# A decoder in one launch: the FP4 feed-forward stage with its quantisation operands in PSUM

## The chip, the cores and the metric

The kernel runs on 1 core of one Trainium2 chip. The metric is the time of one execution on the device in microseconds (us), from a run without the profiler where a median is given. Engines are named as in the profile: PE is the matrix engine (PEld its weight loads), DVE the vector engine, ACT the scalar engine, POOL the GpSimd engine, SP the engine that issues the DMAs. PSUM is the memory that PE writes, in banks of 512 float32 columns; SBUF is the large on-chip memory.

## The reference

Six residual sublayers act on x of 64 sequences by 128 tokens by 128 features. Only the last, a feed-forward layer with FP4 quantisation, is touched. Cut to it:

```python
def fp4_quant_dequant(x):                    # blocks of 16 along the last dim
    scale = max(max(|x|, block) / 6.0, 1e-12)
    idx = searchsorted([0.25, 0.75, 1.25, 1.75, 2.5, 3.5, 5.0], |x / scale|)
    return [0, 0.5, 1, 1.5, 2, 3, 4, 6][idx] * sign(x) * scale
def fp4_linear(x, w):
    return einsum('bsk,nk->bsn', fp4_quant_dequant(x), fp4_quant_dequant(w))
xn = layernorm(x)                            # no gain, no bias
h = silu(fp4_linear(xn, w_gate)) * fp4_linear(xn, w_up)      # 352 columns
x = x + fp4_linear(h, w_down)
```

Rounding to the grid is done by arithmetic: v = x / scale, "power" is v with only its exponent bits kept, "magic" is max(power, 1) times a constant, and (v + magic) - magic is v rounded to the step that its exponent allows.

## The kernel before, in words

The stages run one after the other with a barrier between them; each engine has its own program, written by hand as a loop over steps b, and semaphores order the engines. The last stage, `stage_fp4_ffn`, first quantises its three weight matrices in `fp4_weights` (on DVE alone, one after the other) and then handles one sequence of 128 tokens per step, 64 in all, in a software pipeline:

- DVE: the layer norm's statistics (`norm_statistics`, `norm_moments`) and its application (`norm_apply`) of sequence b+4, the seven quantisation steps of the normalised input x of b+3 (`fp4_step` on buffers `fx`, 128 columns) taken in turn with the seven of the hidden h of b (`fh`, 352 columns), the residual sum of b-2 (L2407), and the product of gate and up of b+1 (`product`, L2403, writes `h`).
- POOL: the rounding of both (`fp4_round`: `rounded`, then `q`) and the two small operations of the norm's rstd.
- PE: `up(b + 2)` transposes the quantised x into the bank `pm`, then multiplies by the gate weights into `pg` and by the up weights into `pu`, both double buffered; `down(b - 1)` transposes the quantised h into the bank `ph` and multiplies by the down weights into `py`.
- ACT: copies the transposed x out (`copy_xT`), applies silu to `pg` (`gate`, writes `gated`), copies the transposed h out (`copy_hT`).

All buffers of the quantisations lie in SBUF before. In the trace, names carry the stage's letter: g for the loop, h_w for the weights. Each engine takes its instructions in the order written; a wait holds up everything behind it on that engine. POOL has no PSUM operand in either kernel.

Of the kernel before, what the change touches and what calls it, by code (L numbers as in the profile page):

```python
# [32 lines left out]
GI = 352  # L33
GI_TILES = [(0, 128), (128, 128), (256, GI - 256)]
QB = 16
# [2172 lines left out]
FP4_STEPS = 7  # L2208
# [3 lines left out]
class Fp4Buffers:  # L2212


    def __init__(self, mem, name, n):
        nb = n // QB
        self.amax = mem.sbuf(f"{name}_amax", [128, nb])
        self.scale = mem.sbuf(f"{name}_scale", [128, 2, nb])
        self.rscale = mem.sbuf(f"{name}_rscale", [128, nb])
        self.v = mem.sbuf(f"{name}_v", [128, n])  # L2220
        self.power = mem.sbuf(f"{name}_power", [128, n])
# [4 lines left out]
        self.steps = mem.sem(f"{name}_steps")  # L2226
        self.round_done = mem.sem(f"{name}_round_done")
        self.q_done = mem.sem(f"{name}_q_done")
# [10 lines left out]
def fp4_step(dve, f, x, b, p, k):  # L2239


    if k == 0:
        if due(b - 1):
            dve.wait_ge(f.q_done, b - 1)
        op = dve.tensor_reduce(f.amax[:], blocks(x), AX.X, ALU.max, apply_absolute_value=True)
    else:
        dve.wait_ge(f.steps, FP4_STEPS * b + k)
    if k == 1:
        op = dve.tensor_scalar(f.scale[:, p], f.amax[:], 1.0 / 6.0, 1e-12, ALU.mult, ALU.max)
    if k == 2:  # L2250
        op = dve.reciprocal(f.rscale[:], f.scale[:, p])
    if k == 3:
        op = dve.tensor_tensor(blocks(f.v[:]), blocks(x), per_block(f.rscale[:]), ALU.mult)  # L2253
    if k == 4:
        op = dve.tensor_scalar(f.power[:].bitcast(U32), f.v[:].bitcast(U32), EXPONENT_BITS, None, ALU.bitwise_and)  # L2255
    if k == 5:
        op = dve.tensor_scalar(f.magic[:, p], f.power[:], 1.0, FP4_MAGIC, ALU.max, ALU.mult)  # L2257
    if k == 6:
        op = dve.scalar_tensor_tensor(out=f.sum[:, p], in0=f.v[:], scalar=FP4_SHRINK, in1=f.magic[:, p],  # L2259
                                      op0=ALU.mult, op1=ALU.add)  # L2260
    op.then_inc(f.steps, 1)


def fp4_round(eng, f, b, p, q_read):

    if due(b):
        eng.wait_ge(f.q_done, b)
    eng.wait_ge(f.steps, FP4_STEPS * b + FP4_STEPS)
# [18 lines left out]
def stage_fp4_ffn(nc, X, w, consts, tiles):  # L2287

    with ExitStack() as ctx:
# [19 lines left out]
        fx, fh = Fp4Buffers(mem, "fx", D), Fp4Buffers(mem, "fh", GI)  # L2309
        ln = NormBuffers(mem, "ln")  # L2310

# [4 lines left out]
        with nc.Block() as block:  # L2316
# [10 lines left out]
            def _(pe):  # L2327
                def up(b, p):
# [3 lines left out]
                    pe.transpose(pm[:, 0:128], fx.q[:, p], consts.ident[:]).then_inc(xT_made, 1)  # L2332
# [3 lines left out]
                    pe.matmul(pg[:, p, 0:GI], xT[:], wT[:, 0], start=True, stop=True)  # L2336
# [23 lines left out]
                up(1, 1)  # L2360
# [3 lines left out]
            def _(act):  # L2364
                def copy_xT(b):
# [3 lines left out]
                    act.activation(xT[:], pm[:, 0:128], ACT.Copy).then_inc(xT_copied, 1)  # L2369

                def gate(b, p):
# [3 lines left out]
                    act.activation(gated[:, p], pg[:, p, 0:GI], ACT.Silu).then_inc(gated_done, 1)  # L2375
# [16 lines left out]
                for b in (0, 1):  # L2392
                    copy_xT(b)
                    gate(b, b)
# [3 lines left out]
            def _(dve):  # L2398
                def product(b, p):
                    if due(FP4_STEPS * b):  # L2400
                        dve.wait_ge(fh.steps, FP4_STEPS * b)
# [6 lines left out]

                def step(b, p, last):

                    if inside(b + 4):
                        norm_statistics(dve, ln, X[:, b + 4], b + 4, p)
                    for k in range(FP4_STEPS):
                        if k == 0 and inside(b + 3):
                            dve.wait_ge(ln.xn_done, b + 4)
                        if inside(b + 3):
                            fp4_step(dve, fx, ln.xn[:, 1 - p], b + 3, 1 - p, k)
                        if k == 0 and inside(b):
                            dve.wait_ge(h_done, b + 1)
                        if inside(b):  # L2420
                            fp4_step(dve, fh, h[:], b, p, k)
                        if k == 1 and inside(b + 4):
                            norm_moments(dve, ln, p)
                        if k == 2 and inside(b - 2):
                            residual(b - 2)
                    if inside(b + 1):
                        product(b + 1, 1 - p)
                    if inside(b + 4):
                        norm_apply(dve, ln, X[:, b + 4], b + 4, p)

                for b in range(4):
                    norm_statistics(dve, ln, X[:, b], b, b % 2)
                    norm_moments(dve, ln, b % 2)
                    norm_apply(dve, ln, X[:, b], b, b % 2)
                    if b < 3:
                        dve.wait_ge(ln.xn_done, b + 1)
                        for k in range(FP4_STEPS):
                            fp4_step(dve, fx, ln.xn[:, b % 2], b, b % 2, k)
                product(0, 0)
# [3 lines left out]
            def _(pool):  # L2443
                def step(b, p, last):
                    if inside(b + 4):
                        norm_rsqrt(pool, ln, consts, b + 4, p)
                    if inside(b + 3):
                        fp4_round(pool, fx, b + 3, 1 - p, xT_made)
                    if inside(b):
                        fp4_round(pool, fh, b, p, hT_made)  # L2450

                for b in range(4):
                    norm_rsqrt(pool, ln, consts, b, b % 2)
                    if b < 3:
# [4 lines left out]
def fp4_weights(nc, mem, raw, wT, wdT, consts):  # L2459

    NW = 3 * 128
    fp4 = Fp4Buffers(mem, "w", NW)
    pt = mem.psum("pt", [128, 2, 512])
    made, copied = mem.sem("made"), mem.sem("copied")
    with nc.Block() as block:
        @block.vector
        def _(dve):
            for n in range(3):
                for k in range(FP4_STEPS):
                    fp4_step(dve, fp4, raw[:, n], n, n % 2, k)  # L2470
                fp4_round(dve, fp4, n, n % 2, made)
# [13 lines left out]
        def _(act):  # L2485
            for n in range(3):
                act.wait_ge(made, n + 1)
# [7 lines left out]
class Consts:  # L2495


    def __init__(self, mem):
# [4 lines left out]
        self.minus_half = mem.sbuf("minus_half", [128, 1])  # L2503

# [10 lines left out]
def build(nc, w):  # L2515
    with ExitStack() as ctx:
# [14 lines left out]
        with nc.Block() as block:  # L2531
# [10 lines left out]
            def _(dve):  # L2542
                dve.memset(consts.eps[:], EPS).then_inc(const_set, 1)
                dve.memset(consts.minus_half[:], -0.5).then_inc(const_set, 1)

# [88 lines left out]
```

## Time and profile before

| | us |
|---|---|
| runs without the profiler, median of 3 | 3545.29 (3538.16 to 3550.68) |
| the profiled execution | 3544.79 |
| its span, first to last instruction | 3543.0 |
| of it, the last stage's loop from the first to the last product | 336.4 |

The span counts from the first to the last instruction of the core, and what lies around it is 1.79 us. Of the span, DVE is busy 72%, PE 90%, ACT 64%, POOL 43%; but the stages have different limits, so the last stage is read by itself.

### The profile page before, as it was taken

How to read it: one execution, taken by the hardware profiler on the slowest of the kernel's cores; microseconds unless marked ns; L12 is line 12 of the kernel's file. 1: busy time of each engine (PE TensorE's matmuls, PEld its weight loads, DVE VectorE, ACT ScalarE, POOL GpSimd, SP SyncE). 2: the span in 40 equal slices, each digit the busy share in tenths (PEclk: the TensorE clock that was granted, in tenths of full speed). 3: DMA queues.
4: the chain of work that ended last, by engine and by line, in shares of the span. 5: the costliest groups of instructions: out<-in, count | busy, mean ns of one | idle time of the engine just before them, and what ended most of it. 6: DMA issues, size and time to landing. Idle time of an engine off the chain costs nothing. (4 is left out here: it accounts for less than half of the span.)

```text
span 3543.0 us, 97418 instructions
## 1 busy us (share of the span) xinstructions
PE 3203.3 (90%) x27357; PEld 2344.3 (66%) x27357; DVE 2562.7 (72%) x8325; ACT 2250.2 (64%) x8816; POOL 1538.9 (43%) x2512
## 2 busy tenths in 40 slices
PE   7999999899999999999999995888997999977666
PEld 4666566688777777778777784665764666644444
DVE  7888888577777777777777772116666888869997
ACT  6888888566666666666666662326776999962221
POOL 6888888212111111111111110006655777746664
PEclk9999999899999999999999998999998999986885
DMA  4000000100000000000000001320000000000000
GB/s 141 0 0 0 0 0 0 75 4 7 7 7 6 7 7 7 7 7 6 6 7 6 7 5 41 83 73 22 17 13 6 5 5 6 5 2 6 12 18 12
DMA packets 80625, 57.48 MB, mean 16 GB/s; under 512 B 24801, under 2 KB 74413, under 8 KB 80160
## 3 DMA queue, kind: packets, MB, share of 16 engines
q1 hardware_dynamic: 76192, 45.27, 4.6%
q0 software_dynamic: 4096, 8.16, 0.8%
q8 instruction: 157, 2.57, 0.3%
q14 instruction: 180, 1.47, 0.1%
HBM read 32.67 MB, written 20.97 MB: 15 GB/s over the span
## 5 line engine op out<-in xcount | busy, mean ns | idle before, releaser
L896 DVE COPY b_prT<-b_tr 128x512 f32<-128x512 f32 x512 | 352.9, 689 | 289.9 <-PE b_tr L786 251.3
L1156 ACT ACTIVATE b_pr<-b_sc,b_low 128x205 f32<-128x205 f32 x1024 | 431.3, 431 | 58.3 <-DVE b_low L872 31.3
L478 ACT ACTIVATE a_pr<-a_sc,a_low 128x128 f32<-128x128 f32 x1024 | 365.5, 384 | 37.0 <-POOL a_pn L522 26.4
L1214 POOL TENSOR_TENSOR b_ln_var<-b_ln_mean_var,all_eps 128x1 f32<-128x1 f32 x64 | 12.0, 187 | 834.7 <-DVE b_ln_mean_var L140 834.7
L887 DVE TENSOR_SCALAR b_pn<-b_pr,b_rec 128x205 f32<-128x205 f32 x1024 | 293.9, 328 | 72.5 <-issue 17.1
L786 PE MATMUL b_tr<-all_ident,b_pn 128*128 128x128 f32 x2048 | 326.5, 282 | 20.2 <-issue 9.2
L2124 ACT ACTIVATE f_pr<-f_sc,f_low 128x77 f32<-128x77 f32 x1024 | 320.6, 339 | 10.2 <-DVE f_low L2015 2.8
L786 PEld LDWEIGHTS b_tr<-all_ident,b_pn 128*128 128x128 f32 x2048 | 228.4, 142 | 107.1 <-issue 85.5
L513 POOL TENSOR_TENSOR a_kx<-a_qk,w_hsel 128x512 f32<-128x512 f32 x256 | 291.8, 1151 | 2.4 <-DVE a_qk L349 2.4
L872 DVE TENSOR_REDUCE b_low<-b_sc 128x4 f32<-128x820 f32 x256 | 256.4, 1002 | 10.0 <-PE b_sc L774 10.0
L265 PE MATMUL a_sc<-a_kx,a_qk 128*128 128x512 f32 x512 | 262.3, 594 | 0.0
L774 PE MATMUL b_sc<-b_kT,b_q 64*128 64x205 f32 x2048 | 255.7, 369 | 0.0
L803 PE MATMUL b_pm<-b_prT,b_vt 128*64 128x128 f32 x2048 | 219.4, 292 | 35.7 <-issue 25.5
L478 ACT ACTIVATION_READ_ACCUMULATOR a_pr<-a_sc,a_low 128x1 f32 x1024 | 227.8, 222 | 0.0
L2124 ACT ACTIVATION_READ_ACCUMULATOR f_pr<-f_sc,f_low 128x1 f32 x1024 | 224.8, 220 | 0.0
L276 PEld LDWEIGHTS a_tr<-all_ident,a_pn 128*128 128x128 f32 x1024 | 127.8, 141 | 135.0 <-issue 126.6
L1156 ACT ACTIVATION_READ_ACCUMULATOR b_pr<-b_sc,b_low 128x1 f32 x1024 | 209.0, 204 | 0.0
L803 PE MATMUL b_pm<-b_prT,b_vm 128*64 128x128 f32 x2048 | 207.3, 280 | 0.0
L774 PEld LDWEIGHTS b_sc<-b_kT,b_q 64*128 64x128 f32 x2048 | 172.6, 192 | 45.6 <-issue 42.3
L1165 ACT ACTIVATE b_oT<-b_pm 128x256 f32<-128x256 f32 x256 | 97.8, 382 | 159.2 <-PE b_pm L803 157.9
L487 ACT ACTIVATE a_prT<-a_tr 128x512 f32<-128x512 f32 x256 | 155.7, 608 | 67.2 <-PE a_tr L276 67.2
L367 DVE TENSOR_REDUCE a_low<-a_sc 128x4 f32<-128x512 f32 x256 | 173.6, 678 | 30.7 <-PE a_sc L265 30.3
(289 smaller groups left out, 8814.0 us busy)
## 6 DMA issues: line engine op xcount, KB each, us to landing
scratch_x<-b_zeros SPq DMA_DIRECT2D x12, 512.0 KB, 5.0
e_xr<-scratch_x SPq DMA_DIRECT2D x24, 256.0 KB, 2.9
scratch_y<-e_yr SPq DMA_DIRECT2D x24, 256.0 KB, 2.4
all_X<-in_x SPq DMA_DIRECT2D x8, 512.0 KB, 7.0
e_w<-in_e_w SPq DMA_DIRECT2D x16, 256.0 KB, 3.1
out_x<-all_X SPq DMA_DIRECT2D x8, 512.0 KB, 3.2
w_mask<-in_mask SPq DMA_DIRECT2D x1, 2464.0 KB, 9.0
b_cT<-in_ctxT SPq DMA_DIRECT2D x32, 77.0 KB, 2.0
```

The lines of the kernel that those rows point to most:

```text
L265: pe.matmul(sc[:, u % 2], qk[:, p, 0], kx[:, p, u], start=False, stop=True).then_inc(scored, 1)
L367: dve.tensor_reduce(low[:, u % 2], sc[:, u % 2].rearrange("p (g k) -> p g k", g=NG), AX.X, ALU.min).then_inc(low_found, 1)
L478: op = act.activation(pr[:, u % 2, g], sc[:, u % 2, 128 * g:128 * g + 128], ACT.Exp, bias=low[:, u % 2, g:g + 1], scale=-1.0, accum_out=su ...
L513: pool.tensor_tensor(kx[:, p, u], qk[:, p, 1].unsqueeze(1).broadcast_to([128, NG, 128]), hsel[:, NG * u:NG * u + NG].unsqueeze(2).broadcas ...
L774: last = pe.matmul(sc[:, j % 2, h, KN * i:KN * i + KN], q[r, p, 2 * j + i], kT[r, p, 2 * j + i], start=True, stop=True, tile_position=(XD ...
L786: last = pe.transpose(tr[:, o:o + 128], pn[:, j % 2, 2 * i + h, 128 * t:128 * t + 128], consts.ident[:])
L803: last = pe.matmul(po[XD * h:XD * h + XD, 128 * i:128 * i + 128], v[:, p, f:f + XD], prT[:, j % 2, i, h, t], start=t == 0, stop=t == 1, ti ...
L872: dve.tensor_reduce(low[:, j % 2].rearrange("p (i h) -> p h i", h=2), sc[:, j % 2, :, 0:2 * KN].rearrange("p h (i k) -> p h i k", i=2), AX ...
L887: op = dve.tensor_scalar(pn[:, j % 2, g, 0:KN], pr[:, j % 2, g, 0:KN], rec[:, j % 2, g:g + 1], None, ALU.mult)
L896: dve.tensor_copy(prT[:, j % 2, i].rearrange("p h t q -> p (h t q)"), tr[:]).then_inc(prT_made, 1)
L1156: op = act.activation(pr[:, j % 2, g, 0:KN], sc[:, j % 2, h, KN * i:KN * i + KN], ACT.Exp, bias=low[:, j % 2, g:g + 1], scale=-1.0, accum_ ...
L2124: op = act.activation(pr[:, u % 2, g], sc[:, u % 2, CK * g:CK * g + CK], ACT.Exp, bias=low[:, u % 2, g:g + 1], scale=-1.0, accum_out=sums[ ...
```

## The change

Everything lies in the last stage (and its weights). The quantisation's v and its block maxima and reciprocal scales (now one buffer, t) lie in PSUM, for x the power too. For h and for the weights, magic is made by ACT in two activations (`fp4_magic`: a Relu with scale and bias, then an Identity with bias), and the seventh step becomes `fp4_sum`, which for h runs one step later. The norm is applied by ACT (`normalise`) with a shift made by two more small operations on POOL. DVE's order, PE's distance (`up(b + 1)` in place of `up(b + 2)`) and ACT's order are new; `pg` has one buffer in place of two, and both transpositions share one bank.

```diff
     def __init__(self, mem, name, v, t, power=None):
...
+        self.on_act = power is None
+        self.n = 5 if self.on_act else 6
...
+def fp4_magic(act, f, consts, b, p):
+
+    act.wait_ge(f.steps, f.n * b + f.n)
+    if due(b - 1):
+        act.wait_ge(f.round_done, b - 1)
+    act.activation(f.magic[:, p], f.power, ACT.Relu, bias=consts.magic[:, 0:1], scale=FP4_MAGIC)\
+        .then_inc(f.magic_done, 1)
+    act.wait_ge(f.magic_done, 2 * b + 1)
+    act.activation(f.magic[:, p], f.magic[:, p], ACT.Identity, bias=consts.magic[:, 1:2]).then_inc(f.magic_done, 1)
+
+
+def fp4_sum(dve, f, b, p):
+
+    if due(b - 1):
+        dve.wait_ge(f.round_done, b - 1)
+    if f.on_act:
+        dve.wait_ge(f.magic_done, 2 * b + 2)
...
+    dve.scalar_tensor_tensor(out=f.sum[:, p], in0=f.v, scalar=FP4_SHRINK, in1=f.magic[:, p], op0=ALU.mult,
+                             op1=ALU.add).then_inc(f.sum_done, 1)
...
-        pm = mem.psum("pm", [128, 512])
-        pg = mem.psum("pg", [128, 2, 512])
+        pt = mem.psum("pt", [128, 512])
+        pm, ph = pt[:, 384:512], pt[:, 0:384]
+        pg = mem.psum("pg", [128, 512])
         pu = mem.psum("pu", [128, 2, 512])
-        ph = mem.psum("ph", [128, 512])
...
+        pfx = mem.psum("pfx", [128, 512])
+        pfh = mem.psum("pfh", [128, 512])
+        fh = Fp4Buffers(mem, "fh", pfh[:, 0:GI], pfh[:, GI:GI + GI // QB])
+        fx = Fp4Buffers(mem, "fx", pfx[:, 0:D], pfx[:, 2 * D:2 * D + D // QB], pfx[:, D:2 * D])
...
                     pe.wait_ge(xT_copied, b + 1)
-                    pe.matmul(pg[:, p, 0:GI], xT[:], wT[:, 0], start=True, stop=True)
+                    if due(b):
+                        pe.wait_ge(gated_done, b)
+                    pe.matmul(pg[:, 0:GI], xT[:], wT[:, 0], start=True, stop=True)
...
                 def step(b, p, last):
-                    if inside(b + 2):
-                        up(b + 2, p)
+                    if inside(b + 1):
+                        up(b + 1, 1 - p)
...
                 def step(b, p, last):
-                    if inside(b + 2):
-                        copy_xT(b + 2)
-                        gate(b + 2, p)
+                    if inside(b + 1):
+                        copy_xT(b + 1)
+                    if inside(b + 3):
+                        normalise(b + 3, 1 - p)
+                    if inside(b):
+                        fp4_magic(act, fh, consts, b, p)
+                    if inside(b + 1):
+                        gate(b + 1, 1 - p)
...
                 def step(b, p, last):
 
+                    if inside(b + 2):
+                        dve.wait_ge(ln.xn_done, b + 3)
+                    x_step(b + 2, p, 0)
+                    if inside(b):
+                        product(b, p)
+                    x_step(b + 2, p, 1)
+                    if inside(b):
+                        dve.wait_ge(h_done, b + 1)
+                    h_step(b, p, 0)
+                    x_step(b + 2, p, 2)
+                    if inside(b - 1):
+                        fp4_sum(dve, fh, b - 1, 1 - p)
+                    for k in range(1, 4):
+                        h_step(b, p, k)
+                        x_step(b + 2, p, k + 2)
+                    h_step(b, p, 4)
+                    if inside(b + 2):
+                        fp4_sum(dve, fx, b + 2, p)
...
+                    if inside(b - 2):
+                        residual(b - 2)
```

On ACT, a step of the loop stood like this before (g_xT is the copy of the transposed x, g_gated the gate, g_hT the copy of the transposed h):

```order
L2369 ACTIVATE g_xT<-g_pm 128x128
L2373 REGISTER_ALU
L2375 ACTIVATE g_gated<-g_pg 128x352
L2379 REGISTER_ALU
L2381 ACTIVATE g_hT<-g_ph 128x256
L2383 ACTIVATE g_hT<-g_ph 96x128
```

and stands like this now (g_ln_xn is the applied norm, g_fh_magic the two activations of `fp4_magic`):

```order
L2413 ACTIVATE g_xT<-g_pt 128x128
L2404 ISA
L2405 REGISTER_ALU
L2406 ISA
L2406 ACTIVATE g_ln_xn<-all_X,g_shift,g_ln_rstd 128x128
L2273 ISA
L2275 REGISTER_ALU
L2276 ACTIVATE g_fh_magic<-g_fh_power,all_magic 128x352
L2278 ISA
L2279 ACTIVATE g_fh_magic<-g_fh_magic,all_magic 128x352
L2419 ACTIVATE g_gated<-g_pg 128x352
L2425 ACTIVATE g_hT<-g_pt 128x256
```

Three activations have come in, and the gate stands behind the two that make magic.

On DVE, the changed program from the product of one step on reads as follows (the last step before the loop; g_pfx and g_pfh are the PSUM banks that hold v and t of x and of h):

```order
L2453 TENSOR_TENSOR g_h<-g_pu,g_gated 128x352
L2253 TENSOR_SCALAR g_fx_scale<-g_pfx 128x8
L2247 TENSOR_REDUCE g_pfh<-g_h 128x22
L2255 RECIPROCAL g_pfx<-g_fx_scale 128x8
L2290 SCALAR_TENSOR_TENSOR g_fh_sum<-g_pfh,g_fh_magic 128x352
L2253 TENSOR_SCALAR g_fh_scale<-g_pfh 128x22
L2259 TENSOR_TENSOR g_pfx<-g_ln_xn,g_pfx 128x128
L2255 RECIPROCAL g_pfh<-g_fh_scale 128x22
L2263 TENSOR_SCALAR g_pfx<-g_pfx 128x128
L2259 TENSOR_TENSOR g_pfh<-g_h,g_pfh 128x352
L2267 TENSOR_SCALAR g_fx_magic<-g_pfx 128x128
L2263 TENSOR_SCALAR g_fh_power<-g_pfh 128x352
```

The product has moved from the end of the step to its start, ahead of everything that reads h, and h's sum has moved out of its own sequence into the next one's.

## Rows read from the trace of the kernel before

**Rows 1.** First to last product: us, busy PE, PEld, DVE, ACT, POOL, PEclk, DMA, GB/s.
```profile
3187.40:3523.80 336.40, 241.97 (x864) 152.62 (x865) 316.34 (x1173) 76.00 (x247) 218.99 (x366) 0.75 0.04 11
```
**Rows 2.** The line of the product: duration ns min/median/max, first and last start.
```profile
L2403 DVE TENSOR_TENSOR g_h<-g_pu,g_gated x64: 518/525/526, 3187.4 to 3523.8; 128x352 f32<-128x352 f32 x64
```
**Rows 3.** Busy time in an undisturbed stretch and in two at the lower clock, columns as above.
```profile
3289.40:3330.80 41.40, 29.39 (x112) 18.11 (x112) 40.50 (x153) 9.65 (x33) 28.72 (x49) 0.83 0.04 13
...
3471.40:3477.80 6.40, 5.19 (x14) 3.29 (x14) 5.29 (x21) 1.28 (x4) 3.51 (x6) 0.50 0.00 0
...
3306.70:3310.20 3.50, 3.25 (x7) 1.72 (x7) 3.47 (x16) 0.61 (x2) 2.08 (x4) 0.52 0.00 0
```
**Rows 4.** DVE's groups in that undisturbed stretch: busy us, mean ns of one.
```profile
L2249 DVE TENSOR_SCALAR g_fh_scale<-g_fh_amax 128x22 f32<-128x22 f32 x8 | 5.8, 721 | 0.0
L2259 DVE SCALAR_TENSOR_TENSOR g_fh_sum<-g_fh_v,g_fh_magic 128x352 f32<-128x352 f32 x9 | 4.6, 516 | 0.0
L2253 DVE TENSOR_TENSOR g_fh_v<-g_h,g_fh_rscale 128x352 f32<-128x352 f32 x8 | 4.1, 514 | 0.0
L2245 DVE TENSOR_REDUCE g_fh_amax<-g_h 128x22 f32<-128x352 f32 x8 | 4.1, 510 | 0.0
L156 DVE TENSOR_SCALAR g_ln_xn<-all_X,g_ln_mean_var,g_ln_rstd 128x128 f32 x8 | 3.4, 430 | 0.0
L2257 DVE TENSOR_SCALAR g_fh_magic<-g_fh_power 128x352 f32<-128x352 f32 x8 | 2.7, 333 | 0.0
L2255 DVE TENSOR_SCALAR g_fh_power<-g_fh_v 128x352 uint32<-128x352 uint32 x8 | 2.6, 331 | 0.0
L2253 DVE TENSOR_TENSOR g_fx_v<-g_ln_xn,g_fx_rscale 128x128 f32<-128x128 f32 x8 | 2.2, 273 | 0.0
```
**Rows 5.** Timeline of one step, DVE and POOL: start us, duration us.
```profile
3330.84 0.53 DVE L2403 TENSOR_TENSOR g_h<-g_pu,g_gated 128x352 f32<-128x352 f32 x1
...
3331.28 0.40 DVE L156 TENSOR_SCALAR g_ln_xn<-all_X,g_ln_mean_var,g_ln_rstd 128x128 f32 x1
...
3332.56 0.79 POOL L2273 TENSOR_TENSOR g_fh_q<-g_fh_rounded,g_fh_scale 128x352 f32<-128x352 f32 x1
3332.66 0.72 DVE L2249 TENSOR_SCALAR g_fh_scale<-g_fh_amax 128x22 f32<-128x22 f32 x1
...
3333.97 0.51 DVE L2253 TENSOR_TENSOR g_fh_v<-g_h,g_fh_rscale 128x352 f32<-128x352 f32 x1
...
3334.41 0.21 DVE L2255 TENSOR_SCALAR g_fx_power<-g_fx_v 128x128 uint32<-128x128 uint32 x1
```
**Rows 6.** The line of h's scale over the whole stage, columns as in rows 2.
```profile
L2249 DVE TENSOR_SCALAR g_fh_scale<-g_fh_amax x64: 165/721/724, 3188.9 to 3524.9; 128x22 f32<-128x22 f32 x64
```
**Rows 7.** DVE copies out of PSUM in other stages, columns as in rows 4.
```profile
L896 DVE COPY b_prT<-b_tr 128x512 f32<-128x512 f32 x512 | 352.9, 689 | 289.9 <-PE b_tr L786 251.3 <-issue 30.7 <-DVE all_X L908 5.5
...
L395 DVE COPY a_oT<-a_po 128x128 f32<-128x128 f32 x64 | 17.6, 276 | 2.1 <-PE a_po L287 1.9
```
**Rows 8.** ACT's groups: the gate; an activation from SBUF with an operand per partition.
```profile
L2375 ACT ACTIVATE g_gated<-g_pg 128x352 f32<-128x352 f32 x64 | 29.7, 464 | 146.9 <-PE g_pu L2337 146.9
...
L1641 ACT ACTIVATE d_beta<-all_ident,w_gain 128x128 f32<-128x128 f32 x1 | 0.4, 384 | 0.0
```
**Rows 9.** Timeline of ACT at the lower clock, gate to gate.
```profile
3474.31 0.46 ACT L2375 ACTIVATE g_gated<-g_pg 128x352 f32<-128x352 f32 x1 [2.93 <-PE g_pu L2337]
...
3480.65 0.46 ACT L2375 ACTIVATE g_gated<-g_pg 128x352 f32<-128x352 f32 x1 [2.93 <-PE g_pu L2337]
```
**Rows 10.** Timeline of ACT at the higher clock: x copied, then the gate.
```profile
3332.43 0.28 ACT L2369 ACTIVATE g_xT<-g_pm 128x128 f32<-128x128 f32 x1 [1.14 <-PE g_pm L2332]
...
3334.37 0.46 ACT L2375 ACTIVATE g_gated<-g_pg 128x352 f32<-128x352 f32 x1 [1.66 <-PE g_pu L2337]
```
**Rows 11.** Timeline of DVE: two dependent steps of the first weight matrix.
```profile
3157.75 0.55 DVE L2245 TENSOR_REDUCE h_w_amax<-w_raw 128x24 f32<-128x384 f32 x1 [1.94 <-PEq L100]
3158.34 0.18 DVE L2249 TENSOR_SCALAR h_w_scale<-h_w_amax 128x24 f32<-128x24 f32 x1
```

More of the change, by code:

```diff
@@ L2242, in fp4_step @@
     if k == 0:
+        if due(b):
+            dve.wait_ge(f.steps, f.n * b)
+        op = dve.tensor_reduce(f.t, blocks(x), AX.X, ALU.max, apply_absolute_value=True)
+    else:
+        dve.wait_ge(f.steps, f.n * b + k)
+    if k == 1:
         if due(b - 1):
             dve.wait_ge(f.q_done, b - 1)
-        op = dve.tensor_reduce(f.amax[:], blocks(x), AX.X, ALU.max, apply_absolute_value=True)
-    else:
-        dve.wait_ge(f.steps, FP4_STEPS * b + k)
-    if k == 1:
-        op = dve.tensor_scalar(f.scale[:, p], f.amax[:], 1.0 / 6.0, 1e-12, ALU.mult, ALU.max)
@@ L2250, in fp4_step @@
[L2250 to L2260, printed above, removed]
@@ L2261, in fp4_step @@
-    op.then_inc(f.steps, 1)
+        op = dve.tensor_scalar(f.scale[:, p], f.t, 1.0 / 6.0, 1e-12, ALU.mult, ALU.max)
+    if k == 2:
+        op = dve.reciprocal(f.t, f.scale[:, p])
+    if k == 3:
+        if due(b):
+            dve.wait_ge(f.sum_done, b)
+        op = dve.tensor_tensor(blocks(f.v), blocks(x), per_block(f.t), ALU.mult)
+    if k == 4:
+        if f.on_act and due(b):
+            dve.wait_ge(f.magic_done, 2 * b)
+        op = dve.tensor_scalar(f.power.bitcast(U32), f.v.bitcast(U32), EXPONENT_BITS, None, ALU.bitwise_and)
@@ new lines, in fp4_step @@
+    if k == 5:
+        if due(b - 1):
+            dve.wait_ge(f.round_done, b - 1)
+        op = dve.tensor_scalar(f.magic[:, p], f.power, 1.0, FP4_MAGIC, ALU.max, ALU.mult)
+    op.then_inc(f.steps, 1)
+def fp4_magic(act, f, consts, b, p):
[6 more added lines that the diff above has]
+    act.activation(f.magic[:, p], f.magic[:, p], ACT.Identity, bias=consts.magic[:, 1:2]).then_inc(f.magic_done, 1)
@@ L2364, in _, with normalise @@
             def _(act):
+                def normalise(b, p):
+                    if due(b - 1):
+                        act.wait_ge(fx.steps, fx.n * (b - 1) - 2)
+                    act.wait_ge(shift_done, b + 1)
+                    act.activation(ln.xn[:, p], X[:, b], ACT.Identity, bias=shift[:, p:p + 1],
+                                   scale=ln.rstd[:, p:p + 1]).then_inc(ln.xn_done, 1)
                 def copy_xT(b):
@@ L2368, in copy_xT @@
                     act.wait_ge(xT_made, b + 1)
-                    act.activation(xT[:], pm[:, 0:128], ACT.Copy).then_inc(xT_copied, 1)
+                    act.activation(xT[:], pm, ACT.Copy).then_inc(xT_copied, 1)
                 def gate(b, p):
@@ L2374, in gate @@
                     act.wait_ge(gu_made, b + 1)
-                    act.activation(gated[:, p], pg[:, p, 0:GI], ACT.Silu).then_inc(gated_done, 1)
+                    act.activation(gated[:, p], pg[:, 0:GI], ACT.Silu).then_inc(gated_done, 1)
                 def copy_hT(b):
@@ L2399, in product @@
                 def product(b, p):
[L2400 to L2401 removed]
+                    if due(b):
+                        dve.wait_ge(fh.steps, fh.n * b)
                     dve.wait_ge(gated_done, b + 1)
@@ L2433, in _ @@
                     norm_moments(dve, ln, b % 2)
-                    norm_apply(dve, ln, X[:, b], b, b % 2)
-                    if b < 3:
+                    if b < 2:
                         dve.wait_ge(ln.xn_done, b + 1)
-                        for k in range(FP4_STEPS):
-                            fp4_step(dve, fx, ln.xn[:, b % 2], b, b % 2, k)
-                product(0, 0)
+                        for k in range(fx.n):
+                            x_step(b, b, k)
+                        fp4_sum(dve, fx, b, b)
                 over_sequences(dve, step, **steps)
@@ L2468, in _ @@
             for n in range(3):
-                for k in range(FP4_STEPS):
+                for k in range(fp4.n):
                     fp4_step(dve, fp4, raw[:, n], n, n % 2, k)
+                fp4_sum(dve, fp4, n, n % 2)
                 fp4_round(dve, fp4, n, n % 2, made)
@@ L2486, in _ @@
             for n in range(3):
+                fp4_magic(act, fp4, consts, n, n % 2)
                 act.wait_ge(made, n + 1)
@@ L2503, in __init__ @@
         self.minus_half = mem.sbuf("minus_half", [128, 1])
+        self.minus_one = mem.sbuf("minus_one", [128, 1])
+        self.magic = mem.sbuf("magic", [128, 2])
         self.gate = mem.sbuf("gate", [128, B])
```

91 lines of the change are left out of this document (52 added, 39 removed).

## The prediction

> **What bounds the kernel now.** I read the last stage by itself, since the change touches nothing else: first busy time by stretch, then the line of the product, which comes once per sequence, then DVE's groups and the timeline of a step. From the first product to the last there are 64 starts in 336.4 us [rows 2], so 63 steps of 5.34 us. In the undisturbed stretch eight steps take 41.40 us, 5.17 us each, and DVE is busy in 40.50 of them, 98% [rows 3]: there DVE is the bound, although over the whole stage it reads 94% and PE shows 72% [rows 1]. The clock of PE is not steady: it is granted 0.75 on average in the stage [rows 1], that is, it stands at 1.2 GHz about half of the time and at 2.4 GHz otherwise. In a step at the lower clock ACT goes from gate to gate in 6.34 us [rows 9] and DVE is busy in 5.29 of 6.40 us only [rows 3]: there the chain through PE and ACT is the bound (copy of h, product with the down weights, transposition of x, its copy, gate and up products, gate). But a short stretch at 0.52 lies within the undisturbed one [rows 3] and costs nothing: PE works two steps ahead and has slack. The difference of 5.34 and 5.17, 0.17 us per step, is what the longer low stretches cost.
>
> The reader should also see the wait hidden in DVE's busy time. The scale of h, 22 columns, takes 0.721 us [rows 4]; it starts while POOL makes q of h and ends with it [rows 5], and at best it takes 0.165 us [rows 6]. So 0.56 us of every step is DVE standing still in an instruction.
>
> **What goes and what comes on DVE.** Removed per step: h's magic 0.333, the applied norm 0.430 [rows 4], and the stall of the scale, 0.721 - 0.165 = 0.56 us, since its input now comes from PSUM, which POOL does not touch. The Trainium skill, "SBUF — State Buffer", section "Who interferes with whom", says that POOL shares a port pair with DVE's two-port modes and that one of them blocks the other fully, while a DVE instruction with at most one SBUF input outside those modes does not contend; rows 5 agree, and by this rule the stall goes.
>
> Operations that read PSUM go one column per cycle: a copy of 128 columns takes 0.276 us, one of 512 takes 0.689 [rows 7], so 1.08 ns per column, and 352 columns take 0.517. So h's power grows from 0.331 [rows 4] to 0.517; x's power and magic, which I put at 0.276 each, grow by some 0.06 each (a like operation takes 0.21 now [rows 5]). DVE's own work is then 5.17 - 0.33 - 0.43 - 0.56 + 0.19 + 0.12 = 4.16 us per step.
>
> Does a PSUM operand cost DVE more besides? The product reads PSUM, h's v does not; the next instruction starts 0.44 us after either [rows 5], and they last 0.525 [rows 2] and 0.514 [rows 4]. So 0.01 us at most for reading. No row shows DVE writing PSUM: the bounds are nothing and 0.085 us (all the time that a shortest operation holds DVE, 0.165 - 0.08); I take nothing, as for the reads, which are the nearest rows. The Trainium skill, "Perfetto Trace Analysis", section "Optimizing Scalar/DVE Operations", gives an overhead of about 60 ns for DVE on SBUF and 125 ns on PSUM. By it, an estimate, ten operations on the path would lose 0.65 us per step and the time would come out near 3588 us; the rows of the product and of v speak against it.
>
> **The new loop.** DVE will not run at 4.16, because the product of the next step now waits for a gate that stands behind `fp4_magic` on ACT, and magic waits for h's power, which comes from the product of this step. The loop, with an instruction starting 0.08 us before its forerunner ends (rows 5: 0.53 long, next after 0.44) and 0.04 us after a result that it needs [rows 11]:
> - product 0.525 + 0.04, reduction 0.510 - 0.08, a short one of x 0.085, h's sum of the step before 0.516 - 0.08, h's scale 0.085, x's v 0.273 - 0.08, h's reciprocal 0.10, x's power 0.196, h's v 0.514 - 0.08, x's magic 0.196, h's power to its end 0.517: 3.24 us.
> - ACT: an activation from SBUF with an operand per partition takes 0.384 for 128 columns [rows 8]; ACT's columns cost (0.464 - 0.28) / 224 = 0.83 ns [rows 8, 10], so 0.57 for 352. Hand-over 0.10 (register instructions stand ahead of it), 0.57, own wait 0.05, 0.57, gate 0.46 [rows 8], hand-over 0.05: 1.80 us. The hand-overs are estimates from the 0.04 of rows 11.
>
> Together 5.04 us, against 5.17: a gain of 0.13 instead of 1.0. The rest turns into a wait of DVE for ACT's gate of some 0.8 us in each step. What is queued behind it is all of h and the next scale of x; POOL and PE wait in turn, and have time (POOL is busy in 28.72 of 41.40 us [rows 3] and gets two operations of some 0.2 us more).
>
> **The low clock.** The chain at the lower clock stays: the same copies and products, so 6.34 us in either kernel. At the higher one it loses half of PE's 5.19 us per step [rows 3], so about 3.75. Against 5.04 it has 1.3 us of slack, and no store of finished steps any more: PE is one step ahead in place of two and `pg` has one buffer, so PE cannot start the gate product before the last gate is read. The short low stretch of rows 3 holds 3.25 us of PE's work, half of which, 1.6, is lost to the clock; 0.3 of that is then no longer hidden, and with one such stretch in about two steps (the mean clock of 0.83 in rows 3) that is 0.15 per step. I take 0.10, as part of them will fall on PE's idle time, with 0 and 0.35 as the bounds (the latter if half of all steps take 6.34). The 0.17 of before I keep. Mean step: 5.04 + 0.17 + 0.10 = 5.31 us; 63 x (5.31 - 5.34) = -1.9 us.
>
> **Outside the loop.** The weights have nothing beside them: for each of three matrices, DVE loses magic (0.36 and a hand-over of 0.04; rows 4, from 352 columns to 384), power grows from 0.36 to 0.55, and ACT's two activations at 384 columns (0.384 + 0.21 = 0.60 each) and 0.2 of hand-overs lie on the path: 1.40 + 0.19 - 0.40 = 1.19, times three 3.6 us. At the head the norm goes through two more operations of POOL and one of ACT, but two sequences instead of three are quantised before the first product; at the end the last magic lies open (1.2). I put head and tail at +0.5.
>
> Sum against the profiled execution: 3544.79 - 1.9 + 3.6 + 0.5 = 3547.0; the median is 0.5 above that execution, so 3547 us. What a measurement of this kernel can tell from no change is 0.3%, 10.6 us.
>
> **Rivals.**
> - *The gate comes early enough and the low clock stays hidden* (faster). For it: the slack of 1.3 us, and that activations of ACT may overlap at their ends, which I didn't count. Without the 0.10 and with half of the 0.17 the step is 5.12, at which the gain is 3547 - 63 x 0.19 = 3535 us; with 0.2 of overlap in ACT's part, 4.92 and 3522 us. Against it: one buffer less.
> - *The low clock bites* (slower). PE's chain becomes the bound in every low stretch: with half of the steps at 6.34 and half at 5.04 the mean is 5.69, so 3544.8 + 22 + 4.1 + 0.5 = 3571 us. For it: the clock is low about half of the time now, and only the store of two steps hides it. It decides from a mean of 5.45, where about a third of the steps take 6.34.
> - *DVE's writes to PSUM cost what no row shows* (slower): six on the path at up to 0.085 are 0.5, a step of 5.8 and 3578 us; that the stall of the scale stays (0.56) would cost the same. Against it: reads from PSUM cost nothing.
>
> **How the numbers follow.** Likeliest, no change to be told, 3547 us: 0.40; its own range is 3535 to 3556. Faster: 0.32. Slower through the low clock: 0.18; through PSUM or a stall that stays: 0.10. The range from 3522 to 3573 leaves out about 0.08 below (an overlap on ACT above 0.2) and 0.12 above (most of the third rival and the worst of the second).
>
> **What would show it.** In the new trace: h's scale at about 0.18 and not 0.72; h's power at 0.52; the two activations of magic at 0.57; DVE busy near 83% in a stretch without low clock, waiting before the product for ACT's gate; 5.0 between products there and 6.3 in long low stretches; each weight matrix 1.2 us longer. I am wrong if DVE does not wait for the gate (then it runs at 4.2 or waits elsewhere), if operations with PSUM outputs are longer than their rows of before, or if the gate waits for PE in most steps.

## The result and the profile after

The changed kernel takes 3538.51 us (median of 20 executions, 3530.62 to 3546.95), the kernel before beside it 3546.82 us (20 executions): a ratio of 0.9975, 95% interval 0.9966 to 0.9984. It is faster, by 8.3 us or 0.23%. That is less than the 0.3% which I had taken as the limit of what can be told, but the whole interval lies below 1, so the kernel did get faster. I had forecast 3547 us and no change to be told; the time lies within the range that I gave for that case, but 8.5 us below the forecast. The profiled execution took 3541.29 us (span 3539.5), 2.8 above the median of the changed kernel; that of the kernel before lies 2.0 below its own.

Busy time by stretch, the columns of [rows 1]: first to last product, six undisturbed steps, and one step with a short stretch at the lower clock.

```profile
3190.40:3519.10 328.70, 230.69 (x866) 138.02 (x866) 269.90 (x1054) 174.90 (x437) 219.44 (x488) 0.82 0.04 11
...
3350.59:3380.72 30.13, 18.07 (x84) 10.69 (x84) 26.00 (x103) 16.56 (x43) 21.45 (x49) 0.99 0.06 17
3304.80:3310.06 5.26, 4.37 (x14) 2.63 (x14) 4.27 (x18) 2.80 (x7) 3.97 (x10) 0.68 0.00 0
```

Against [rows 1, 3]: 63 steps in 328.70 us are 5.22 each (before 5.34). Undisturbed steps take 5.02 (30.13 / 6; before 5.17), and DVE is busy in 26.00 of 30.13 us there, 86%, where it was 98%. The granted clock of the stage rose from 0.75 to 0.82: PE stood at 1.2 GHz in about a third of the stage and no longer in half of it. The groups of DVE, the columns of [rows 4]:

```profile
L2247 DVE TENSOR_REDUCE g_pfh<-g_h 128x22 f32<-128x352 f32 x57 | 30.1, 528 | 0.0
L2453 DVE TENSOR_TENSOR g_h<-g_pu,g_gated 128x352 f32<-128x352 f32 x57 | 29.9, 525 | 31.5 <-ACT g_gated L2419 31.5
L2263 DVE TENSOR_SCALAR g_fh_power<-g_pfh 128x352 uint32<-128x352 uint32 x56 | 29.4, 525 | 0.0
L2290 DVE SCALAR_TENSOR_TENSOR g_fh_sum<-g_pfh,g_fh_magic 128x352 f32<-128x352 f32 x57 | 28.9, 507 | 0.0
L2259 DVE TENSOR_TENSOR g_pfh<-g_h,g_pfh 128x352 f32<-128x352 f32 x56 | 28.7, 513 | 0.0
L2255 DVE RECIPROCAL g_pfh<-g_fh_scale 128x22 f32<-128x22 f32 x56 | 16.3, 292 | 0.0
L2267 DVE TENSOR_SCALAR g_fx_magic<-g_pfx 128x128 f32<-128x128 f32 x56 | 15.9, 284 | 0.0
L2263 DVE TENSOR_SCALAR g_pfx<-g_pfx 128x128 uint32<-128x128 uint32 x56 | 13.2, 236 | 0.0
L2253 DVE TENSOR_SCALAR g_fh_scale<-g_pfh 128x22 f32<-128x22 f32 x56 | 9.4, 168 | 0.0
```

h's scale fell from 0.721 us [rows 4] to 0.168, h's power rose from 0.331 to 0.525, and DVE now waits before the product, for ACT's gate, 31.5 us in 57 steps. The loop behind that wait stands in the timeline (start, duration), an undisturbed step first and then one in which PE falls to 1.2 GHz:

```profile
3375.62 0.53 DVE L2453 TENSOR_TENSOR g_h<-g_pu,g_gated 128x352 f32<-128x352 f32 x1 [0.16 <-ACT g_gated L2419]
...
3378.42 0.53 DVE L2263 TENSOR_SCALAR g_fh_power<-g_pfh 128x352 uint32<-128x352 uint32 x1
...
3379.05 0.59 ACT L2276 ACTIVATE g_fh_magic<-g_fh_power,all_magic 128x352 f32<-128x352 f32 x1 [1.14 <-DVE g_fh_power L2263]
...
3379.68 0.59 ACT L2279 ACTIVATE g_fh_magic<-g_fh_magic,all_magic 128x352 f32<-128x352 f32 x1
3380.17 0.44 ACT L2419 ACTIVATE g_gated<-g_pg 128x352 f32<-128x352 f32 x1
3380.72 0.52 DVE L2453 TENSOR_TENSOR g_h<-g_pu,g_gated 128x352 f32<-128x352 f32 x1 [0.68 <-ACT g_gated L2419]
...
3384.15 1.38 PE L2375 MATMUL g_pu<-g_wT,g_xT 128*128 128x352 f32 x2
...
3385.63 0.46 ACT L2419 ACTIVATE g_gated<-g_pg 128x352 f32<-128x352 f32 x1 [0.35 <-PE g_pu L2375]
3386.13 0.53 DVE L2453 TENSOR_TENSOR g_h<-g_pu,g_gated 128x352 f32<-128x352 f32 x1 [0.62 <-ACT g_gated L2419]
```

From the product to the end of h's power 3.33 us, from there through both activations of magic and the gate to the next product 1.77: 5.10. Undisturbed steps alternate between 5.10 and 4.95: the hand-overs from h's power to ACT and from the gate to DVE take 0.10 and 0.11 us in the step shown, and 0.03 each in the one before it. In the last step shown PE's up product ends at 3385.53 and the gate waits for it by 0.35: the step takes 5.41. A weight matrix takes 5.30 us from reduction to reduction, where it took 4.18 (3157.75 to 3161.93 in the kernel before); DVE's timeline shows the wait for ACT:

```profile
3156.36 0.56 DVE L2247 TENSOR_REDUCE h_pf<-w_raw 128x24 f32<-128x384 f32 x1 [1.94 <-PEq L100]
...
3160.00 0.56 DVE L2290 SCALAR_TENSOR_TENSOR h_w_sum<-h_pf,h_w_magic 128x384 f32<-128x384 f32 x1 [1.33 <-ACT h_w_magic L2279]
...
3161.66 0.55 DVE L2247 TENSOR_REDUCE h_pf<-w_raw 128x24 f32<-128x384 f32 x1
```

### The profile page after: what moved, and what is told of

It reads as the page before. It is cut to its first block and busy times, and to the rows that moved or that the text cites. A ratio compares the mean times of both kernels' runs of the same rounds, so it can differ in the third digit from the quotient of the medians.

```text
span 3539.5 us, 98130 instructions
## 1 busy us (share of the span) xinstructions
PE 3171.7 (90%) x27203; PEld 2326.9 (66%) x27357; DVE 2512.2 (71%) x8197; ACT 2354.8 (67%) x9014; POOL 1542.3 (44%) x2640
```

## The experiments

My theory after seeing the result: the undisturbed step is the loop of 5.0 us through DVE's h, ACT's magic and the gate, and only the price of the low clock came out otherwise. Rivals: the one buffer of the gate product, PE's chain, the PSUM operands, the shared bank. Ratios are against the kernel before on the same chip, with their 95% intervals; the changed kernel's is 0.9975. Differences in us between two runs are those of their medians, which can come from two chips; where the ratios say otherwise, both are given. Three expectations below count 18 slow steps in the run with the maxima in PSUM; by its trace it is 10 above 5.6 us and 4 at 5.4.

**Where the stall goes.** One edit to the kernel before, then the PSUM operands taken out of the changed one.

```diff
-        self.amax = mem.sbuf(f"{name}_amax", [128, nb])
+        self.amax = mem.sbuf(f"{name}_amax", [128, nb]) if amax is None else amax
...
-        fx, fh = Fp4Buffers(mem, "fx", D), Fp4Buffers(mem, "fh", GI)
+        pfh = mem.psum("pfh", [128, 512])
+        fx, fh = Fp4Buffers(mem, "fx", D), Fp4Buffers(mem, "fh", GI, pfh[:, 0:GI // QB])
```

> The kernel before with one edit: the block maxima of h lie in PSUM, so that h's scale reads PSUM while POOL makes q of h. If the stall of the scale is the port that DVE and POOL share (first theory), the scale falls from 0.72 to about 0.17 us and DVE from 5.17 to 4.6 us per step; at the low clock the chain stays at 6.3, so 10 to 35 us faster than before. Rival (the stall moves to the next operation of DVE whose operands all lie in SBUF, the scale of x or the reciprocal): the scale is short, another operation is longer by 0.4 to 0.56, and the time stays within 5 us of before.

3518.88 us, ratio 0.9932 (0.9916 to 0.9948): 28 us faster than before, and faster than the changed kernel by 20 (by the ratios 15). h's scale, columns of [rows 2]:

```profile
L2249 DVE TENSOR_SCALAR g_fh_scale<-g_pfh x64: 169/180/182, 3188.1 to 3500.3; 128x22 f32<-128x22 f32 x64
```

Undisturbed steps took 4.56 and 4.73 us and no other operation of DVE grew by more than 0.01 us. So one small tile in PSUM takes away the stall and holds more than the whole gain; the rest of the change gives 15 to 20 us back.

```diff
-        pfx = mem.psum("pfx", [128, 512])
-        pfh = mem.psum("pfh", [128, 512])
+        pfx = mem.sbuf("pfx", [128, 512])
+        pfh = mem.sbuf("pfh", [128, 512])
```

> The changed kernel with the operands of the last stage's quantisations back in SBUF, everything else (order, ACT's magic, norm on POOL and ACT, one bank for both transpositions) as changed. First theory: h's scale, or the next operation with all operands in SBUF, stalls again behind POOL's q of h by 0.5 us, h's power falls from 0.52 to 0.33; both lie in the loop, so the step grows by 0.2 to 0.4 us and the time by 10 to 25 us. Rival (the PSUM operands gave nothing, since the new order had already moved DVE's small operations away from POOL's q): unchanged or up to 12 us faster, by the shorter power and the shorter small operations.

3598.17 us, ratio 1.0150 (1.0137 to 1.0164): 60 us slower than the changed kernel, more than either theory gave. In its timeline two other operations are held, x's power until POOL's rounding of h is done and x's magic until POOL's q of h is done:

```profile
3197.14 0.99 POOL L2299 TENSOR_TENSOR g_fh_rounded<-g_fh_sum,g_fh_magic 128x352 f32<-128x352 f32 x1 [0.95 <-DVE g_fh_sum L2290]
...
3197.46 0.75 DVE L2263 TENSOR_SCALAR g_pfx<-g_pfx 128x128 uint32<-128x128 uint32 x1
...
3198.21 1.08 POOL L2303 TENSOR_TENSOR g_fh_q<-g_fh_rounded,g_fh_scale 128x352 f32<-128x352 f32 x1
...
3198.57 0.80 DVE L2267 TENSOR_SCALAR g_fx_magic<-g_pfx 128x128 f32<-128x128 f32 x1
```

They take 0.75 and 0.80 us instead of 0.24 and 0.28, both inside the loop: undisturbed steps of 5.77 to 5.93, and PE at 1.2 GHz more often (0.63 over the stage). h's scale itself is short here, 0.170 us, though all its operands lie in SBUF again: in the new order it is over before POOL starts its rounding of h. The new order needs the PSUM operands, for other operations than the one that had stalled.

**What closes the loop.** Three places for h's magic.

```diff
-                    if inside(b):
-                        fp4_magic(act, fh, consts, b, p)
                     if inside(b + 1):
                         gate(b + 1, 1 - p)
+                    if inside(b):
+                        fp4_magic(act, fh, consts, b, p)
```

> The changed kernel with ACT's gate ahead of the two activations that make h's magic numbers, in place of behind them. First theory (the loop product, h's power, magic, gate, product sets 5.0 us): the gate no longer waits for h's power, DVE stops waiting for the gate at the high clock and runs at its own 4.3 to 4.5 us there; the low-clock steps stay at 6.3. With the clock low in a third of the stage the time falls by 10 to 40 us. Rival (the chain through PE and ACT is the bound as soon as DVE is faster, or magic in front of the copy of h's transposition delays that chain): no gain, or up to 10 us slower.

3587.69 us, ratio 1.0138 (1.0115 to 1.0160): 49 us slower than the changed kernel (by the ratios 58). My theory fell here: with the gate free of magic the undisturbed step got no shorter, and the rival was right. Steps that are at the high clock throughout stay at 5.01 to 5.09. Most others hold a stretch at 1.2 GHz and take 5.6 to 6.6 us, or 7.1 to 7.2 where they are at 1.2 GHz throughout, so the mean step is 5.90. ACT's waits (us in total, times, longest) now lie before the gate:

```profile
ACT g_gated L2419 <- PE g_pu L2375: 89.8, 48, 2.4
```

In the changed kernel ACT makes magic while PE makes the gate and up products. Behind the gate the two activations, 1.2 us, stand in front of the copy of h's transposition, and so in PE's chain: gate, magic, copy, down product, transposition and copy of x, gate and up products (5.08 us from gate to gate at the high clock).

```diff
                     if inside(b - 1):
                         copy_hT(b - 1)
+                    if inside(b):
+                        fp4_magic(act, fh, consts, b, p)
```

> The changed kernel with h's magic on ACT behind the gate and behind the copy of h's transposition, where ACT waits for PE's down product and the next transposition of x (1.2 to 1.4 us at the high clock, the two activations take 1.18). First theory: magic then delays neither the gate nor the copies, the loop of 5.04 us is broken, DVE runs at its own 4.3 to 4.5 us in undisturbed steps and waits little for the gate; low-clock steps stay at 6.3. With the share of low-clock steps between those of the changed kernel (8 of 63) and of the kernel before with the maxima in PSUM (18 of 63) the time is 3500 to 3512 us. Rival (ACT's own order binds again: the copy of x's transposition now stands behind magic, which waits for h's power): steps of 5 us or more, 3535 us or slower.

(It is taken out ahead of the gate as above.) 3538.67 us, ratio 0.9976 (0.9965 to 0.9986), as the changed kernel. DVE no longer waits for the gate, but a mean step is 5.08; the sum of h in some steps waits for magic instead:

```profile
3300.91 0.52 DVE L2290 SCALAR_TENSOR_TENSOR g_fh_sum<-g_pfh,g_fh_magic 128x352 f32<-128x352 f32 x1 [0.55 <-ACT g_fh_magic L2279]
...
3302.66 0.78 POOL L2303 TENSOR_TENSOR g_fh_q<-g_fh_rounded,g_fh_scale 128x352 f32<-128x352 f32 x1
...
3304.21 0.38 ACT L2425 ACTIVATE g_hT<-g_pt 128x256 f32<-128x256 f32 x1 [0.88 <-PE g_pt L2382]
...
3305.27 0.59 ACT L2279 ACTIVATE g_fh_magic<-g_fh_magic,all_magic 128x352 f32<-128x352 f32 x1
3305.89 0.53 DVE L2290 SCALAR_TENSOR_TENSOR g_fh_sum<-g_pfh,g_fh_magic 128x352 f32<-128x352 f32 x1
```

From one sum to the next (POOL's rounding and q, PE's transposition, ACT's copy, magic) it is 4.98 us: another loop of the same length. Neither theory had it.

```diff
-                    if inside(b):
-                        fp4_magic(act, fh, consts, b, p)
...
                     h_step(b, p, 4)
+                    h_step(b, p, 5)
```

> The changed kernel with h's magic back on DVE, right behind h's power, power in PSUM as well. First theory: ACT has nothing ahead of the gate, DVE's own work is the bound, 4.33 us busy in the changed kernel plus 0.45 for magic from PSUM: 4.8 us in undisturbed steps in place of 5.04, low-clock steps at 6.3 and more of them: 3525 to 3535 us. Rival (the loop of 5.04 is not set by magic on ACT but by PE): steps stay at 5.0 or grow, 3538 us or slower.

(h's power goes to a PSUM tile.) 3538.55 us, ratio 0.9983 (0.9971 to 0.9995): the time that I gave the rival, for another reason. DVE hardly waits for the gate (4.3 us in 260), steps are 4.86 and 5.33. My 4.8 left out the turn of DVE's program loop, in every second step: 0.26 us without an operation, hidden behind the wait for the gate in the changed kernel, now lie open. Magic costs as much on DVE as in ACT's loop.

Last, x and everything up to the gate one sequence earlier, so that this sequence's magic stands ahead of the gate of the next but one:

```diff
-                    if inside(b + 1):
-                        up(b + 1, 1 - p)
+                    if inside(b + 2):
+                        up(b + 2, p)
...
                     if inside(b):
                         fp4_magic(act, fh, consts, b, p)
-                    if inside(b + 1):
-                        gate(b + 1, 1 - p)
+                    if inside(b + 2):
+                        gate(b + 2, p)
...
-                    x_step(b + 2, p, 0)
+                    x_step(b + 3, 1 - p, 0)
```

> The changed kernel with x's norm, its quantisation, its transposition, the gate and up products and ACT's gate one sequence earlier (PE two sequences ahead, as in the kernel before), one buffer for the gate product's result. First theory: what made the loop of 5.0 us is that the gate of the next sequence stands behind this sequence's magic; with the gate of the next but one there, the loop spans two steps, DVE stops waiting for the gate, and its own work sets 4.4 to 4.6 us in undisturbed steps; with some 18 steps at 6.3 us the time is 3505 to 3520 us. Rival (another loop of about 5 us, through the sum of h that waits for magic, binds at once, as when magic was put last): steps of 5.0, 3535 us or slower.

3513.69 us, ratio 0.9930 (0.9913 to 0.9947), 25 us faster than the changed kernel (by the ratios 16). Five steps from its windows:

```profile
3233.28:3255.68 22.40, 15.38 (x70) 9.79 (x70) 21.23 (x87) 14.15 (x37) 17.99 (x41) 0.92 0.08 23
```

4.48 us per step, DVE busy in 95%: a loop that spans two steps binds no longer, and DVE is the bound again.

**The low clock.** One buffer against two, then needless work on PE in both kernels.

```diff
-        pg = mem.psum("pg", [128, 512])
+        pg = mem.psum("pg", [128, 2, 512])
...
-                    if due(b):
-                        pe.wait_ge(gated_done, b)
```

> The changed kernel with two buffers for the gate product's result, so that PE no longer waits until ACT has read the last one. If the loop through DVE's h, ACT's magic and ACT's gate sets the pace and PE has slack (first theory), nothing moves: within 2 us of the changed kernel, steps of 5.0 us undisturbed and about 6.3 at the low clock, as with one buffer. If the one buffer is what the low clock makes dear (rival: the 0.10 us per step that the prediction added for it), the low-clock steps get shorter and the time falls by some 6 us.

3535.96 us, ratio 0.9975 (0.9965 to 0.9985): no difference by the ratio, and steps with a short low stretch still take 5.22. The one buffer costs nothing that can be told.

```diff
+                def warm(n):
+                    for t in range(n):
+                        pe.transpose(junk[:, 0:128], consts.ident[:], consts.ident[:])
...
                     pe.transpose(pm, fx.q[:, p], consts.ident[:]).then_inc(xT_made, 1)
+                    warm(2)
...
                     last.then_inc(hT_made, 1)
+                    warm(3)
```

> The changed kernel with five needless transpositions of constants per sequence on PE, placed where PE waits for ACT's copies, to keep the clock at 2.4 GHz. If the low clock still costs the changed kernel some 0.15 us per step (first theory), the slow steps go and the time falls by up to 9 us, if the clock is held; undisturbed steps stay at 5.04. If the low clock is hidden by PE's slack (rival), nothing moves even where the granted clock rises. If the needless work doesn't raise the clock, it lengthens PE's chain by up to 0.7 us at the low clock and the time rises.

> The kernel before with the same five needless transpositions per sequence on PE. First theory: the slow steps go with the low clock, the step falls from 5.34 to 5.17 us, 10 us faster than before. Rival (the stretches of low clock are not what makes the steps of 6.3 us, or the work doesn't hold the clock): unchanged or up to 15 us slower.

The changed kernel: 3530.92 us, ratio 0.9958 (0.9944 to 0.9973). The kernel before: 3531.34 us, ratio 0.9960 (0.9947 to 0.9973). The clock is held at 2.4 GHz nearly throughout, in the changed kernel

```profile
3200.00:3480.00 280.00, 199.48 (x1051) 131.71 (x1052) 241.09 (x948) 151.75 (x390) 198.57 (x447) 0.99 0.04 11
```

and in the kernel before

```profile
3200.00:3480.00 280.00, 200.27 (x1034) 137.64 (x1034) 273.90 (x1031) 64.22 (x217) 194.53 (x326) 0.97 0.04 11
```

and no step above 5.3 us is left in either. This decides the case: with the clock held the two kernels take the same time. The low clock costs the kernel before 14 us (0.40%) to 15.5 us (medians), the changed kernel 6 to 7.6, and that difference is the whole gain. Why less? Both once more:

> The kernel before once more, unedited, to have the granted clock of many executions and a second trace. First theory (the changed kernel loses less to the low clock because it gets fewer long stretches of it): the whole-run clock of the kernel before lies below that of the changed kernel (0.948 to 0.959 in 20 executions), about 0.940 to 0.950, and the trace shows again some 20 of 63 steps wholly at 0.5. Rival (as much low clock in both, but each stretch costs the changed kernel less): clocks of 0.948 to 0.959 and some 10 such steps.

> The changed kernel once more, unedited, for a second trace. First theory: at most some 10 of 63 steps wholly at 0.5, undisturbed pairs of 4.95 and 5.10 us, and steps with a short low stretch at 5.16 to 5.26. Rival: the first trace was a lucky one, and some 20 steps are wholly at 0.5.

Before: 3542.91 us, ratio to itself 0.9996 (0.9981 to 1.0011). The granted clock over a whole execution is 0.941 to 0.955, median 0.946, in these 12; in the 20 of the changed kernel it is 0.948 to 0.959, median 0.955. The changed kernel's one new execution took 3534.86 us. The windows of the new trace of before show how a long low stretch goes, step by step:

```profile
3216.51:3221.62 5.11, 4.65 (x13) 3.18 (x14) 5.04 (x20) 0.28 (x2) 3.59 (x7) 0.50 0.00 0
3221.62:3227.05 5.43, 4.28 (x13) 2.75 (x12) 5.24 (x20) 1.28 (x4) 3.52 (x7) 0.50 0.00 0
3227.05:3233.37 6.32, 5.17 (x15) 3.29 (x14) 5.17 (x19) 1.29 (x4) 3.48 (x7) 0.50 0.17 50
3233.37:3238.72 5.35, 3.93 (x19) 2.34 (x17) 5.20 (x19) 1.65 (x6) 3.52 (x7) 0.94 0.13 39
```

The sequences that PE has done ahead cover the first step (5.11) and most of the second (5.43), then the chain of 6.3 [rows 9] shows (ACT's gates are 6.34 apart all the while, 3221.62 to 3227.96). In this trace 31 of 63 steps lie wholly at 0.5 and 12 are above 5.6 us; in the first one 21 and 9. The changed kernel has 9 (at 0.50 to 0.57) and 8, and in its second trace 2 and none: there 23 steps hold a short low stretch and take 5.17 to 5.19 instead of 4.95, because the gate waits for PE:

```profile
3321.62 1.38 PE L2375 MATMUL g_pu<-g_wT,g_xT 128*128 128x352 f32 x2
...
3322.39 0.59 ACT L2279 ACTIVATE g_fh_magic<-g_fh_magic,all_magic 128x352 f32<-128x352 f32 x1
...
3323.09 0.46 ACT L2419 ACTIVATE g_gated<-g_pg 128x352 f32<-128x352 f32 x1
```

The up product ends at 3323.00 and the gate starts 0.09 us behind it; in undisturbed steps it starts 0.1 before magic ends, which is at 3322.98 here. So the changed kernel gets fewer long low stretches, and loses a little in each short one, which cost nothing before. Three versions with its loop (two buffers for the gate product, two banks, the weights' magic on DVE) had none, none and 4 steps above 5.6 us. But they are not gone from every execution: against the same steps with the clock held, nine slow steps cost the first trace 10.6 us, and its short stretches 2.3. What makes the long ones rarer is not settled. Long stretches come back regularly in the three kernels with PE two sequences ahead (before, the maxima in PSUM, the two-ahead version); but the SBUF version and the one with the gate first, one ahead, had many as well.

**The rest.**

```diff
-        pt = mem.psum("pt", [128, 512])
-        pm, ph = pt[:, 384:512], pt[:, 0:384]
+        pm, ph = mem.psum("pm", [128, 512])[:, 0:128], mem.psum("ph", [128, 512])[:, 0:384]
```

> The changed kernel with the two transpositions in banks of their own, as in the kernel before. If the shared bank orders nothing that the semaphores did not order already (first theory), the time stays within 3 us of the changed kernel. If PE's writes for one and ACT's reads for the other hold each other up in the shared bank (rival), 5 us faster or more.

3534.63 us, ratio 0.9977 (0.9966 to 0.9989): no difference by the ratio.

```diff
-    fp4 = Fp4Buffers(mem, "w", pf[:, 0:NW], pf[:, NW:NW + NW // QB])
+    fp4 = Fp4Buffers(mem, "w", pf[:, 0:NW], pf[:, NW:NW + NW // QB], mem.sbuf("w_power", [128, NW])[:])
...
-                fp4_magic(act, fp4, consts, n, n % 2)
```

> The changed kernel with the weights' magic back on DVE, from a tile in SBUF; the per-sequence part is untouched. If the weights' growth of 1.12 us per matrix is ACT's two activations and their hand-overs in a chain with nothing beside it (first theory), each matrix takes 4.2 us again and the time falls by 3 to 3.5 us. Rival (the growth comes from the PSUM operands): each matrix stays at 5 us or more and the time falls by under 1.5 us.

3535.16 us, ratio 0.9981 (0.9971 to 0.9991); against the changed kernel the medians say 3.4 us less and the ratios nothing, so the rows decide:

```profile
3153.99 0.56 DVE L2247 TENSOR_REDUCE h_pf<-w_raw 128x24 f32<-128x384 f32 x1 [1.95 <-PEq L100]
...
3158.39 0.55 DVE L2247 TENSOR_REDUCE h_pf<-w_raw 128x24 f32<-128x384 f32 x1
```

4.40 us per matrix against 5.30 and 4.18: ACT's part is 0.90, three times 2.7 us; the other 0.22 is power that reads PSUM.

Two versions put the findings together: the kernel before with the maxima in PSUM, one buffer for the gate product and the needless transpositions; and the two-ahead version with those transpositions and the weights' magic on DVE.

> The kernel before with the block maxima of h in PSUM (the earlier run that was 28 us faster than before), one buffer for the gate product's result, and five needless transpositions per sequence on PE to hold the clock. First theory: the 18 steps of 6.3 us go, all steps take the 4.65 us that the undisturbed ones took, so 63 x 0.31 = 20 us less than that run: 3499 us. Rival (the one buffer or the needless work binds PE's chain now that DVE is faster): 3515 us or slower, with waits of DVE or ACT for PE.

> The two-ahead version with needless transpositions on PE and with the weights' magic back on DVE. First theory: all steps at the undisturbed 4.4 to 4.6 us, and 3.4 us less for the weights: 3485 to 3500 us. Rival (the loop through the sum of h binds): 3515 us or slower.

3498.18 us, ratio 0.9878 (0.9861 to 0.9895), steps of 4.57 and 4.73 throughout; and 3488.83 us, ratio 0.9853 (0.9834 to 0.9872), the fastest, 1.2 to 1.4% below the changed kernel (ratios, medians). In its windows the clock is full and DVE is the bound:

```profile
3200.00:3460.00 260.00, 201.31 (x1113) 139.46 (x1112) 247.77 (x993) 159.48 (x410) 208.07 (x464) 1.00 0.05 14
```

## Why the prediction was wrong

- **The stall goes**: the number was right, the reason only half. 0.168 us against the 0.165 put in, and the run with the maxima alone in PSUM shows that PSUM ends the stall in the order of before. In the new order the scale is short in SBUF too (0.170); there PSUM keeps x's power and magic from waiting for POOL, which I had not priced. The rule named there (the Trainium skill, "SBUF — State Buffer", "Who interferes with whom") agrees with the SBUF version, where these two wait until POOL is done.
- **PSUM operands cost next to nothing**: right. Power 0.525 for 0.517. The reciprocal of h takes 0.292 us in PSUM and 0.283 in the SBUF version (0.233 before, so another part of the change and not PSUM made it longer), h's v 0.513 and 0.511, h's sum 0.507 and 0.473. The estimate of 3588 us by the Trainium skill's "Perfetto Trace Analysis", section "Optimizing Scalar/DVE Operations", is not borne out: none of these three differs by more than 0.034 us.
- **The new loop, 5.04 us**: right, 5.02 measured (3.33 + 1.77 in the step shown, for 3.24 + 1.80), and DVE waits where it was said to, though for 0.47 us per step (8.0 us in 17) and not 0.8.
- **The low clock, 0.17 kept and 0.10 added**: wrong. This is the step that failed. I took the clock of the kernel before as given, and asked only how much of it the new loop would hide. The 0.10 was about right: in the second trace of the changed kernel the mean step is 5.10 against 5.01 with the clock held, all of it from short stretches. The 0.17 came from long stretches, and was not to be kept: the second trace has none. The first trace, of an execution above the median, does hold 0.17 per step of them (10.6 us), but only 0.04 of short ones, so even there the two terms do not add up to 0.27. By the medians and ratios the low clock costs the changed kernel 6 to 7.6 us, 0.10 to 0.12 per step; 63 x 0.15 = 9 us too much, about the distance from 3547 to 3538.5.
- **Weights +3.6**: 1.12 each, 3.4 us; right. **Head and tail +0.5**: too small. From the first statistics of the norm to the first product it is 1.0 us more (15.2 for 14.2), from the last product to the end 1.2 more (20.4 for 19.2).
- With the clock held, my sum has 3.6 + 0.5 - 63 x 0.13 = -4.1 us between the kernels; the runs have -0.4 by the medians. Besides head and tail, the last steps explain it: a kernel that DVE binds gets shorter steps when nothing is left to prepare (4.67, 4.38, 3.70 in the kernel before with the clock held), one that waits for a loop does not (4.99, 5.24, 4.74).
- The faster rival put the low clock, mostly hidden, at a step of 5.12 and 3535 us, and came nearest, but not for its reason: I gave it slack and an overlap on ACT, not fewer long stretches.

## What to carry to other kernels

A stall that is taken away on the busiest engine shows only up to the next loop: add up the new loop before costing the gain, and look for the single edit that holds the gain (here one tile of 22 columns). A granted clock read in a trace belongs to that kernel and that execution (0.75 and 0.70 over the stage in two traces of the kernel before, 0.82 and 0.86 in two of the changed one), so a term that keeps it through a change needs both bounds. In a loop across engines, moving a link to another slot may only make another loop of the same length; letting it span two sequences opened it.

## What the runs showed of the hardware

- Five needless transpositions per sequence on PE raised the granted clock over 280 us of the stage from 0.77 and 0.71 in two traces to 0.97 (kernel before) and made the kernel 14 us faster by the ratio.
- DVE is held by POOL only in some operations: a scale, a power and a magic with all operands in SBUF, started while POOL was in an operation, lasted 0.5 to 0.6 us longer, until POOL's end, while h's reciprocal (0.283), started in the same way, did not. h's v, which reads two operands in SBUF, took 0.511 where it started ahead of POOL's q of h, and then POOL's q was the longer one (1.02 us for 0.79); in two of the last steps it started behind POOL's rounding and took 1.00 itself. So who started first was not held (all of this in the SBUF version, but for the scale).
